# The last layer of a one-core vision tower: expert rows summed in PSUM by diagonal matrices on TensorE

**Profile.** One profiled execution on the slowest core, in us unless ns is written; L12 is line 12 of the kernel. 1 busy time (PEld: TensorE's weight loads), 2 busy tenths in 40 slices (PEclk: granted clock), 3 DMA queues, 4 the chain that ended last, 5 costly groups with the idle time before them and its releaser, 6 DMA issues.

```text
span 289.5 us, 5522 instructions
## 1 busy us (share of the span) xinstructions
PE 254.8 (88%) x1660; PEld 215.9 (75%) x1661; DVE 172.7 (60%) x475; ACT 128.5 (44%) x325; POOL 129.6 (45%) x146
## 2 busy tenths in 40 slices
PE   8957957878999979969895999999999999995895
PEld 8835634566988954556573899999999999984575
DVE  2599599439288456799793596853333333159611
ACT  4053855754245460442320384435555555505660
POOL 0381010697998000149027572777665555512100
PEclk9979998997599999995999699999999999999899
DMA  7940000000000000002586788788999984040001
GB/s 253 421 117 1 0 1 0 0 2 0 0 0 2 0 2 1 1 15 59 148 291 190 267 275 291 227 294 270 327 319 319 303 304 158 19 141 18 9 19 46
DMA packets 17502, 36.99 MB, mean 128 GB/s; under 512 B 2879, under 2 KB 9414, under 8 KB 17226
## 3 DMA queue, kind: packets, MB, share of 16 engines
q1 hardware_dynamic: 13706, 32.99, 34.7%
q0 software_dynamic: 2080, 2.15, 2.4%
q10 hardware_dynamic: 1696, 1.61, 1.6%
HBM read 34.06 MB, written 4.74 MB: 134 GB/s over the span
## 4 chain that ended last, share of the span: by engine, by line
PE 60%; DVE 22%; DMA 6%; ACT 5%; issue 4%; POOL 1%; ACTq 0%; DVEq 0%; POOLq 0%
PE PS L791 16%; PE PS L798 15%; DMA ssm<-in_ssm 3%; PE PS L589 3%; PE PS L893 2%; PE PS L601 2%; PE PS L571 2%; PE PS L881 2%; PE PS L716 2%; PE PS L658 1%; DMA R<-moe_rows,tabd 1%; PE PS L484 1%; PE PS L670 1%; PE PS L665 1%; DVE R L1642 1%
## 5 line engine op out<-in xcount | busy, mean ns | idle before, releaser
L1570 DVE TENSOR_TENSOR R<-PS,b1blk 128x512 f32<-128x512 f32 x48 | 33.1, 690 | 41.2 <-PE PS L791 39.6
L791 PE MATMUL PS<-R 128*128 x384 | 53.3, 284 | 1.9 <-issue 1.9
L1115 ACT ACTIVATE R<-R 128x512 f32<-128x512 f32 x48 | 30.2, 630 | 52.1 <-DVE R L1570 51.9
L798 PE MATMUL PS<-R 128*128 128x128 f32 x384 | 51.3, 278 | 0.0
L791 PEld LDWEIGHTS PS<-R 128*128 128x128 f32 x384 | 48.6, 198 | 2.9 <-issue 2.8
L798 PEld LDWEIGHTS PS<-R 128*128 128x128 f32 x384 | 47.4, 195 | 0.0
L1804 POOL DMA_INDIRECT moe_out_rows<-R,ixs x32 | 31.4, 981 | 21.7 <-ACT R L1111 16.7
L1799 POOL DMA_INDIRECT R<-moe_rows,tabd x17 | 17.5, 1032 | 20.0 <-DVE tabd L1547 13.4
L456 PE MATMUL PS<-cst 128*128 128x256 f32 x84 | 21.6, 397 | 0.0
L1804 POOL DMA_INDIRECT moe_out_rows<-R,tabp x16 | 16.4, 1024 | 10.4 <-DVE tabp L1582 5.4
L1771 POOL TENSOR_TENSOR R<-R 128x1024 f32<-128x1024 f32 x8 | 18.6, 2356 | 0.1
(11 more groups left out here) (350 smaller groups left out, 521.5 us busy)
## 6 DMA issues: line engine op xcount, KB each, us to landing
R<-in_experts_w SPq DMA_DIRECT2D x48, 512.0 KB, 4.5
R<-in_L_ffn_W SPq DMA_DIRECT2D x2, 1024.0 KB, 11.9
R<-in_patches SPq DMA_DIRECT2D x2, 512.0 KB, 6.5
cst<-in_constants SPq DMA_DIRECT2D x1, 725.0 KB, 8.8
moe_rows<-R SPq DMA_DIRECT2D x1, 520.0 KB
residual_rows<-R SPq DMA_DIRECT2D x1, 520.0 KB
R<-in_tok_weights ACTq DMA_DIRECT2D x1, 512.0 KB, 4.5
RF<-in_L_ffn_Wf SPq DMA_DIRECT2D x2, 256.0 KB, 2.7
```

Of the source, the lines that this page charges most:

```text
L791: last = mm(PS[:, j % RING, c * CAP:(c + 1) * CAP], ring[j][:, c * 128:(c + 1) * 128], xTs[:, bass.ds(begin, CAP)], start=True, stop=True)
L798: last = mm(PS[:, 4 + j % RING, 128:256], hs[:, j % RING, c * CAP:(c + 1) * CAP], ring[j][:, F1 + c * D:F1 + (c + 1) * D], start=c == 0, s ...
L1115: nc.scalar.activation(hs[:, j % RING, :], hpre[:, j % RING, :], ACT.Silu).then_inc(s["hss"], 1)
L1570: v.tensor_tensor(hpre[:, j % RING, :].rearrange("p (c q) -> p c q", c=4), PS[:, j % RING, :].rearrange("p (c q) -> p c q", c=4), bias, AL ...
```

**Old kernel.**

| | before |
|---|---|
| device time, median of 3 runs | 291.29 us (289.57 to 291.4) |
| device time of the profiled execution | 291.39 us |
| span of the profiled execution | 289.5 us |
| TensorE matmuls busy | 254.8 us (88%) |
| VectorE busy | 172.7 us (60%) |
| ScalarE busy | 128.5 us (44%) |
| GpSimd busy | 129.6 us (45%) |

**Reference program.**

```python
combine = jnp.zeros((T, E), x.dtype).at[jnp.arange(T)[:, None], idx].set(w)   # two experts of 64 for each row
eh = jax.nn.silu(jnp.einsum('td,edf->tef', h, W1) + b1)
eo = jnp.einsum('tef,efd->ted', eh, W2) + b2
moe = jnp.einsum('te,ted->td', combine, eo)
shared = (jax.nn.silu(h @ Ws1 + bs1) @ Ws2 + bs2) * SHARED_SCALE
hmoe = (moe + shared).reshape(B, S, D)
f = _ln(hmoe, ffln_g, ffln_b)
f = jax.nn.silu(f @ Wf1 + bf1) @ Wf2 + bf2
return x + hmoe + f
```

**Modification.** The sums move from VectorE to TensorE. For each group the columns of one PSUM place (`sums(g)`, in banks 0 to 2) take up, without being started anew: the experts' biases, `base2` times the identity, and for each of the two expert rows a diagonal matrix of the weights times the rows. VectorE makes the 18 diagonal matrices (`diag`) in two products near the end of the expert loop. The moments and the normalising read PSUM, and the product with `wf2` is added to the same columns, so that one VectorE addition per chunk brings `hmoe + f` to `resg`; GpSimd's additions are gone. Chunk 3 shares banks with chunk 0, so its sums wait for chunk 0's last addition. The warming matmuls go from 17 to 13, the columns turned back go to bank 3, the hidden columns to banks 4 to 7, and the order of the chunks' steps on TensorE, ScalarE and VectorE is written out anew. Left out below is the renaming of a semaphore (`sp_rd` to `p_rd`) in two places.

```diff
 
         yl, xf, fs = carve(R2[:, 2048:], [[NJ, D], [NG, D], [4, N]])
         resg, = carve(R4, [[NG, D]])
+        diag, = carve(R3, [[NJ, 128]])
         st6, mv6 = sb("st6", [128, NG, 6]), sb("mv6", [128, NG, 2])
         nw = sb("nw", [128, 4, NG])
         nwi = sb("nwi", [128, NG], I32)
...
         def in_chunk(g):
 
             return -(-min(N, 128 * g + 128) // CT) - 1
+
+        def sums(g):
+
+            bank, at = {0: (0, 0), 1: (1, 0), 2: (1, 1), 3: (2, 0), 4: (2, 1), 5: (2, 2)}.get(g, (0, g - 5))
+            return PS[0:rows(g), bank, at * D:(at + 1) * D]
 
         def scores(g):
 
...
             for g in range(NG):
                 if g % 4 == 0:
                     pe.wait_ge(s["cmb_sb"], g // 4 + 1)
-                last = mm(PS[0:rows(g), g // 4, (g % 4) * 128:(g % 4 + 1) * 128], cmbT[0:E1, gc(g)], b2all[:, :],
-                          start=True, stop=True)
-                if g % 4 == 3 or g == NG - 1:
-                    last.then_inc(s["sh_ps"], 1)
+                r = rows(g)
+                mm(sums(g), cmbT[0:E1, gc(g)], b2all[:, :], start=g in (0, 1, 3), stop=False, skip_group_check=True)
+                mm(sums(g), ident[0:r, 0:r], base2[0:r, g, :], start=False, stop=False, skip_group_check=True)
 
             pe.wait_ge(s["moe2_in"], 32)
             pe.wait_ge(s["ysbs"], pe_trips * U + RING)
 
-            keep_warm(7, 17)
+            keep_warm(7, 13)
+
+            def combine(c):
+
+                lo, hi = TAIL[c]
+                if c == 0:
+                    pe.wait_ge(s["tabp"], 2)
+                if c == 3:
+                    pe.wait_ge(s["fins"], 1)
+                pe.wait_ge(s[f"yl_in{c}"], 32 * len(even(lo, hi)))
+                for g in range(lo, hi):
+                    r = rows(g)
+                    mm(sums(g), diag[0:r, g, 0:r], yl[0:r, g, :], start=False, stop=False, skip_group_check=True)
+                    last = mm(sums(g), diag[0:r, NG + g, 0:r], yl[0:r, NG + g, :], start=False, stop=True, skip_group_check=True)
+                last.then_inc(s["hms"], 1)
 
             def turn_back(c):
 
                 lo, hi = TAIL[c]
                 pe.wait_ge(s["xfs"], c + 1)
-                if c >= 2:
-                    pe.wait_ge(s["ffs"], c - 1)
+                if c:
+                    pe.wait_ge(s["ffs"], c)
                 for g in range(lo, hi):
                     r = rows(g)
-                    last = tr(PS[:, c % 2, (g - lo) * 128:(g - lo) * 128 + r], xf[0:r, g, :], ident[0:r, 0:r])
+                    last = tr(PS[:, 3, (g - lo) * 128:(g - lo) * 128 + r], xf[0:r, g, :], ident[0:r, 0:r])
                 last.then_inc(s["xf_ps"], 1)
 
             def last_hidden(c):
...
                 for f in range(4):
                     if c:
                         pe.wait_ge(s["fss"], 4 * (c - 1) + f + 1)
-                    mm(PS[:, 2 + f, 0:cols_c.stop - cols_c.start], wf1[:, f * 128:(f + 1) * 128], ff[:, cols_c], start=True, stop=True)\
+                    mm(PS[:, 4 + f, 0:cols_c.stop - cols_c.start], wf1[:, f * 128:(f + 1) * 128], ff[:, cols_c], start=True, stop=True)\
                         .then_inc(s["f1_ps"], 1)
 
-            def last_outputs(c):
-
-                lo, hi = TAIL[c]
-                if c >= 2:
-                    pe.wait_ge(s["fins"], c - 1)
+            def last_outputs(c, lo, hi):
+
                 for g in range(lo, hi):
                     for f in range(4):
-                        if g == lo:
+                        if g == TAIL[c][0]:
                             pe.wait_ge(s["fss"], 4 * c + f + 1)
-                        last = mm(PS[0:rows(g), 6 + c % 2, (g - lo) * 128:(g - lo + 1) * 128], fs[:, f, gc(g)], wf2[:, f, :],
-                                  start=f == 0, stop=f == 3)
-                last.then_inc(s["f2_ps"], 1)
-
+                        last = mm(sums(g), fs[:, f, gc(g)], wf2[:, f, :], start=False, stop=f == 3, skip_group_check=True)
+                if hi == TAIL[c][1]:
+                    last.then_inc(s["f2_ps"], 1)
+
+            combine(0)
+            combine(1)
+            combine(2)
             turn_back(0)
             last_hidden(0)
-            for c in range(1, len(TAIL)):
-                turn_back(c)
-                last_hidden(c)
-                last_outputs(c - 1)
-            last_outputs(len(TAIL) - 1)
+            last_outputs(0, *TAIL[0])
+            turn_back(1)
+            last_hidden(1)
+            combine(3)
+            last_outputs(1, *TAIL[1])
+            turn_back(2)
+            last_hidden(2)
+            lo, hi = TAIL[2]
+            last_outputs(2, lo, lo + 2)
+            turn_back(3)
+            last_outputs(2, lo + 2, hi)
+            last_hidden(3)
+            last_outputs(3, *TAIL[3])
 
         @block.scalar
         def _(act):
...
                     nc.scalar.activation(ixs[:, k:k + 1], tabp[:, bass.ds(it * U + (j - 2), 1)], ACT.Copy)
                     leave(k, ysb)
             for k in (U - 2, U - 1):
-                act.wait_ge(s["y_ps"], act_trips * U + (k + 1))
                 act.wait_ge(s[f"yr_out{k % RING}"], act_before * (16 * U // RING) + 16 * ((k - U) // RING + 1))
                 nc.scalar.activation(ixs[:, k:k + 1], tabp[:, bass.ds(act_trips * U + (k - U), 1)], ACT.Copy)
+                act.wait_ge(s["y_ps"], act_trips * U + (k + 1))
                 leave(k, ysb)
             for g in range(3):
                 part = slice(512 * g, min(N, 512 * g + 512))
...
                 act.wait_ge(s["nrm"], c + 1)
                 for g in range(lo, hi):
                     r = rows(g)
-                    last = nc.scalar.activation(xf[0:r, g, :], base2[0:r, g, :], ACT.Identity, scale=nw[0:r, 1, g:g + 1],
+                    last = nc.scalar.activation(xf[0:r, g, :], sums(g), ACT.Identity, scale=nw[0:r, 1, g:g + 1],
                                                 bias=nw[0:r, 3, g:g + 1])
                 last.then_inc(s["xfs"], 1)
 
...
                 if c < len(TAIL) - 1:
                     normalise(c)
                 act.wait_ge(s["xf_ps"], c + 1)
-                nc.scalar.activation(ff[:, cols_c], PS[:, c % 2, 0:cols_c.stop - cols_c.start], ACT.Identity,
+                nc.scalar.activation(ff[:, cols_c], PS[:, 3, 0:cols_c.stop - cols_c.start], ACT.Identity,
                                      scale=col(GF), bias=col(BF)).then_inc(s["ffs"], 1)
                 for f in range(4):
-                    if (c, f) == (len(TAIL) - 2, 2):
+                    if (c, f) == (len(TAIL) - 2, 0):
                         normalise(c + 1)
                     act.wait_ge(s["f1_ps"], 4 * c + f + 1)
-                    nc.scalar.activation(fs[:, f, cols_c], PS[:, 2 + f, 0:cols_c.stop - cols_c.start], ACT.Silu,
+                    nc.scalar.activation(fs[:, f, cols_c], PS[:, 4 + f, 0:cols_c.stop - cols_c.start], ACT.Silu,
                                          bias=bf1[:, f:f + 1]).then_inc(s["fss"], 1)
         @block.vector
         def _(dve):
...
                     biased(j, bass.ds(it * U + j, 1))
 
             v.memset(mv6[:, :, :], 1.0)
-            for g in range(3):
-                lo, hi = 4 * g, min(4 * g + 4, NG)
-                r = rows(hi - 1)
-                dve.wait_ge(s["sh_ps"], 3 + g + 1)
-                last = v.tensor_tensor(base2[0:r, lo:hi, :], PS[0:r, g, 0:(hi - lo) * D].rearrange("p (b d) -> p b d", d=D),
-                                       base2[0:r, lo:hi, :], ALU.add)
-            link(last)
-
-            def combine(c):
-
-                lo, hi = TAIL[c]
-                dve.wait_ge(s[f"yl_in{c}"], 32 * len(even(lo, hi)))
-                for k in range(2):
-                    for g in range(lo, hi):
-                        r = rows(g)
-                        last = v.scalar_tensor_tensor(base2[0:r, g, :], yl[0:r, k * NG + g, :], wts[0:r, k, g:g + 1],
-                                                      base2[0:r, g, :], ALU.mult, ALU.add)
-                    if k == 0:
-                        link(last)
-                last.then_inc(s["hms"], 1)
+            dve.wait_ge(s["y_ps"], dve_trips * U + 3)
+            for k in range(2):
+                last = v.tensor_tensor(diag[:, k * NG:(k + 1) * NG, :], spread(ident, 1, NG), spread(wts[:, k, :], 2, 128), ALU.mult)
+            last.then_inc(s["tabp"], 1)
 
             def moments(c):
 
...
                 r = 128
                 dve.wait_ge(s["hms"], c + 1)
                 for g in range(lo, hi):
-                    last = v.bn_stats(st6[0:rows(g), g, :], base2[0:rows(g), g, :])
+                    last = v.bn_stats(st6[0:rows(g), g, :], sums(g))
                 link(last)
                 for g in range(lo, hi):
                     last = v.bn_aggr(mv6[0:rows(g), g, :], st6[0:rows(g), g, :])
...
             def finish(c):
                 lo, hi = TAIL[c]
                 dve.wait_ge(s["f2_ps"], c + 1)
-                dve.wait_ge(s["res"], c + 2)
+                if c == 0:
```

(24 more changed lines are left out.)

**Outcome.** Slower: a run takes 1.7% more time than it did.

| | before | changed |
|---|---|---|
| device time, median of 10 runs | 289.66 us (288.63 to 291.55) | 296.04 us (293.03 to 299.66) |
| ratio, changed to before | | 1.017, 95% interval 1.0123 to 1.0216 |
| span of the profiled execution | 289.5 us | 294.0 us |
| device time of the profiled execution | 291.39 us | 295.85 us |

The kernel became slower by 1.7%, about 4.9 us. The ratio leaves out the three slowest executions of the changed kernel (297.51 to 299.66 us, with mean granted clocks of 0.942 and less), and that is why it is smaller than the ratio of the medians.

A forecast was written before the change was run, and what follows sets the result against it. The prediction took TensorE's tail after the expert loop to set the end: about 4.1 us later start plus 1.4 us for chunk 3, together +5.5 us, less 4.0 us won back, net +1.5 us: 292.8 us, range 290.2 to 295.4.

The forecast's parts named there:

- the sums would start behind the warming matmuls: On TensorE after the expert loop: first sum done at about 262.9 us instead of 258.75 on VectorE, 4.15 us later.
- nine added identity matmuls: On TensorE ahead of the first sum: 18 added passes of 0.114 us, costing 2.05 us.
- Four fewer warming matmuls: On TensorE ahead of the first sum: 8 passes fewer at 0.224 us, giving back 1.79 us.
- The time from the first sum to turning back its normalised rows: Chunk 0's step, taken to stay as long, so turning back on TensorE starts about 4.1 us later.
- Chunk 3's sums in the middle of the tail: In TensorE's tail: summing chunk 3 adds 12 passes, 1.4 us.
- 6.7 us of idle time and low clock: TensorE's tail from 260 us: 5.0 us idle plus some 1.7 us lost to lower clock; 4.0 us expected back.
- The net: Whole kernel: +5.5 us of delays less 4.0 us won back, +1.5 us.
- The case held likeliest: Whole kernel: a time within 1% of the kernel before, chance 0.58.
- slower by over 1%: Whole kernel: a time more than 1% above the kernel before, chance 0.29.
- The way to the other side: TensorE's tail: denser work holds clock at 1.0, fills nearly all gaps; all 6.7 us return, kernel takes 290.1 us.

**Why the time came out as it did, and where the prediction missed.**

The main cause: the sums had been made by VectorE, which had stood idle for 2.77 us and began as soon as the rows had landed. They were put on TensorE, where they stand in the program behind 7.38 us of bias and identity products and 5.81 us of warming matmuls. The first sum was done at 266.13 instead of 258.75 us. Taking the 13 warming matmuls out brought the end forward by 5.6 us; putting the bias products and the identity products into two loops, by 2.7 us; both, with four warming matmuls left, by 6.6 us, all counted from the start of the bias products. That last kernel took 0.9881 of the time of the kernel before (0.9845 to 0.9917), where the change as it stands took 1.017. So it is the queue ahead of the first sum that cost, not the summing on TensorE: the first sum came 7.4 us later, and what follows it became 2.88 us shorter (27.87 instead of 30.75), of which 1.40 us is one product that now ran at a granted clock of 1.00.

Point by point:

- The prediction said that the sums would start behind the warming matmuls, later than on VectorE with the same data, and that this would be the largest term. That was so. It put the first sum's end 4.15 us later; it was 7.38 us later.
- The step that failed was one term of that sum: nine added identity matmuls at 18 passes of 0.114 us, 2.05 us in all. Measured, the passes ahead of the warming added 5.01 us: by their starts, warming followed the first bias product after 2.30 us before and after 7.31 us in the changed kernel. The price of a pass had been taken from an even row of output passes, all 128 rows deep. The added matmuls stand in turn with bias products of 64 rows, and with each change of the row count a matmul takes 0.41 us, where it takes 0.22 us (128 rows) or 0.26 us (64 rows) in a row of its own kind. With the bias products made 128 rows deep in the same order, the 36 passes took 4.45 us; with the row counts of the changed kernel but neighbours on different columns, a matmul still took 0.41 to 0.42 us at full clock.
- Four fewer warming matmuls were to give back 1.79 us. They did: 26 passes took 5.81 us, 0.223 us each, as 34 had taken 7.61.
- The time from the first sum to turning back its normalised rows was to stay as long. It fell from 3.27 to 2.82 us: in the kernel before the rows were normalised at 261.56, and TensorE came to them at 262.02, out of its own warming.
- Chunk 3's sums in the middle of the tail were put at 1.4 us; they took 1.43 us (275.33 to 276.76).
- Of 6.7 us of idle time and low clock, 4.0 were to come back. The first turning back began 6.93 us later (262.02 to 268.95), chunk 3's sums added 1.43, and the span grew by 4.5: 3.9 us came back. The 6.7 count some time twice, since their 1.7 us for the clock are taken on whole stretches, idle time included; on the busy time alone the same stretches give 1.2 us. And no working leads to the 4.0, so that it was met is in part luck. The granted clock of 1.00 in the tail was part of what came back, with chunk 1's product with `wf1` at 1.99 us instead of 3.39.
- The net was forecast as +1.5 us and was +4.5 us in the spans, 3.0 us more; the identity term alone is 2.96 us off. By the ratio the time is 1.017 of 289.66, about 294.6 us, near the upper edge of the range of 290.2 to 295.4; the median of all ten executions, 296.04 us, lies above it. That the first of these lies inside is owed to the width of the range, not to the sum. The case held likeliest, a time within 1% of the kernel before, did not come; slower by over 1%, with a chance of 0.29, did.
- The way to the other side, the clock at 1.0 and gaps filled, did come for the clock, and didn't outweigh the late start.

What stays open: how often the clock falls in the alternating stretch, and why. The changed kernel's executions ran from 293.03 to 299.66 us and those with the two loops from 290.48 to 293.82. In one execution of an alternating kernel, the one with neighbours on different columns, the clock fell to 0.50 there, and the products and the warming took 17.55 us instead of 13.19. By the ratios of device times (1.017 against 1.0039 and 0.9881, of some 290 us) the two loops brought 3.8 us, and with four warming matmuls 8.4 us, more than the 2.7 and 6.6 us of the traces; taking the warming out, which leaves the alternation, brought 5.7 us (0.9972), as in the traces (5.6). That falls of the clock make this difference and the spread of the changed kernel is possible from these numbers but not shown: the changed kernel's other executions have no trace here, and its ratio alone is uncertain by some 1.4 us.

**What to carry to other kernels.**

Before work moves to another engine, ask not only what it costs there but what stands ahead of it in that engine's order: filler that was free while the engine waited becomes a delay of its full length once real work queues behind it. A filler's count has to be set again after such a move, against the landing of the data. Where f32 matmuls of 64 and 128 rows stood in turn here, grouping them by depth took 4.67 us instead of 7.38; so try such a grouping, and price a pass from a row with the same neighbours, not from an even one.

**What the runs showed of the hardware that was not expected.**

The change of row count between neighbouring matmuls is the first: 0.41 us against 0.22 us a matmul, with TensorE shown as busy throughout (5.00 of 5.00 us from 255 to 260 in the changed kernel), so that busy time hides it. The other is a scatter that became longer while VectorE made the diagonal matrices. GpSimd's and VectorE's timelines of the changed kernel (start us, busy us, engine, line, what):

```profile
249.06 2.13 POOL L1817 DMA_INDIRECT moe_out_rows<-R,ixs  x1 [0.86 <-ACT R L1138]
251.49 0.98 POOL L1817 DMA_INDIRECT moe_out_rows<-R,ixs  x1 [0.31 <-ACT R L1138]
```

```profile
249.00 1.33 DVE L1656 TENSOR_TENSOR R<-cst,wts 128x1152 f32<-128x1152 f32 x1
...
250.25 1.35 DVE L1656 TENSOR_TENSOR R<-cst,wts 128x1152 f32<-128x1152 f32 x1
```

The scatter's issue that runs beside the two products takes 2.13 us; the next one, and all of the last six before the change, 0.98 us. Counted from the start of the bias products, the last scatter began 1.58 us later in the changed kernel and 0.89 us later in the kernel before, so of the 0.9 us by which the loading of the rows began later (256.25 instead of 255.36), 0.7 came with it. The Trainium skill, "GPSIMD Engine Reference", section "Specifications", names contention between GpSimd and a VectorE instruction with two SBUF inputs, which these products are. The trace shows the coincidence in every kernel with these products, and no run here moved the products away, so that they are the cause is not shown. In the changed kernel it cost nothing, since the warming matmuls covered it; with two loops and four warming matmuls the chain runs through the last scatter and the loading of the rows, so the delay lies on the path there, and what it costs was not measured.
